# A two-layer channel-mixing kernel: the ring of spread matrices turned, the first tile's tables dealt out otherwise, and ScalarE's spreads split

## The chip, the cores and the metric

The kernel runs on the 8 cores of one Trainium2 chip. Each core has its own eighth of the columns of the image and all of its rows; the cores exchange nothing. The time is the device time of the slowest core, in microseconds (us). Of the kernel before, three runs were timed: 433.19, 433.95 and 434.54 us, median 433.95 us. Its profiled execution took 428.93 us, with a span of 427.1 us from the first to the last instruction on core 0, the slowest.

## The reference

Two layers follow one another on an array `x` of 16 channels by 2048 rows (T) by 2048 columns (S). Each layer mixes the 16 channels of every point (t, s) by a matrix that depends on t and on s:

    ret  = x @ (w + I)                                  # one 16x16 matrix for all
    ret += (x . qw1[t]) qw2[t]  +  x * qdd[t]           # rank 2 and a diagonal, by the row t
    ret += (x . kw1[s]) kw2[s]  +  x * kdd[s]           # rank 2 and a diagonal, by the column s

So a layer is x times a 16x16 matrix Q[t] plus x times a 16x16 matrix K[s], and Q[t] holds w + I as well. The kernel computes it as two products and their sum, in float32.

## The kernel before, in words

**Tiles.** The 128 partitions hold 16 channels, 4 rows ("lanes") and two halves of the image: half x channel x lane. A core works through 4 tiles, each of 128 matrices by rows and 128 by columns. A tile's data lie in two buffers in SBUF, `inner` and `outer`; the `outer` regions of two successive tiles share most of their space.

**Phases.** A tile goes through four phases, each of 32 groups of 4 matrices: `k0` (column matrices of layer 0, from `outer` to `inner`), `q0` (row matrices of layer 0, added into `inner`), `q1` (row matrices of layer 1, from `inner` to `outer`), `k1` (column matrices of layer 1, added into `outer`). TensorE runs two phases at a time, group by group in "rounds" (lines of `rounds`): first `k0` of tile 0 alone, then for each tile `q0` with `q1` three groups behind it, then `k1` with the next tile's `k0` one group behind it, and at the end `k1` of tile 3 alone. A round of two phases has 16 matmuls of 64 rows by 64 columns. `k0` and `q0` use the ring `own`, whose products go to the same half of the partitions; `q1` and `k1` use the ring `swap`, whose products go to the other half.

**Spreads.** A 16x16 matrix must act on 4 lanes, so it is spread to 64x64 with zeros between the lanes. Tables `k_table` and `q_table` hold entries as [partition, layer, matrix, 16]; a ring buffer holds the spread form of a step of 16 matrices, [partition, 2 buffers, 16 matrices, 16 channels, 4 lanes], 1024 numbers per partition. A spread on VectorE is one instruction: the table broadcast over lanes, times a mask of 4 lanes in PSUM (`spread_all`, L483 in the profile). Every second step of the ring `swap` is spread by ScalarE, in four instructions of 256 numbers, one for each lane (L530). A spread must wait until its table part is there (`table_wait`) and until TensorE has done with the buffer (`ready_to_spread`); it is issued after the first group of each step (`next_spreads`, `if n % STEP_GROUPS: return []`), in the queue of the engine that also copies products out of PSUM. VectorE adds the products of `q0` and `k1` (L514), ScalarE copies those of `k0` and `q1` (L543). PSUM gives 7 banks, one for each group in flight.

**Tables.** A table step is built from its factors in four or five element-wise instructions (`make`: L287, L294, L297, L301, L306), each from a loaded buffer of factors. VectorE builds three "first" steps (`DIRECT = 4`: steps 0, 2 and 3 of the first `k0`, used at once) and four "pieces". GpSimd builds the first step 1 and all 32 steps of `q_table`, 16 for tiles 0 and 1, 16 for tiles 2 and 3. A piece is the column matrices of one layer and one block of 128, each partition holding some; `save` writes it to a scratch array in HBM (`columns`, L372) and `load_columns` (L379) reads it back spread over the partitions. The block of columns changes between tiles 0 and 1 and between tiles 2 and 3.

**Order.** SyncE issues all loads and stores but one in one order written out by hand: the first tile's 16 chunks of x (512 KB each, two groups of `k0`) with factors between them; then for each tile `load_table(tile, "k1")`, the remaining factors with the first 6 chunks of the next tile, `load_table(tile + 1, "k0")`, and then one store of a chunk at a time, each followed by the load of a chunk of the next tile into the space that it left. VectorE builds its later items after groups of the first `k0` that `MAKES` names.

Of the kernel before, what the change touches and what calls it, by code (L numbers as in the profile page):

```python
# [10 lines left out]
P = 128  # L11
# [30 lines left out]
DIRECT = 4  # L42
MAKES = {4: 3, 12: 4, 16: 5, 20: 6}
EARLY_CHUNKS = 4
# [9 lines left out]
def build(nc, x, base, q_factors, k_factors, out):  # L54
# [56 lines left out]
    def first_matrix(tile, ph, s):  # L111
        return SIDE - STEP * (s + 1) if backwards(tile, ph) else STEP * s

    items = {
        "dve": [("first", 0), ("piece", (0, 0)), ("first", 2), ("first", 3)] + [
            ("piece", (layer, bl)) for layer, bl in ((1, 0), (0, 1), (1, 1))],
        "pool": [("first", 1)] + [("rows", (s, layer, r)) for s in range(LANE_SETS) for r in range(STEPS)
                                  for layer in range(LAYERS)],
    }

    with ExitStack() as ctx:
# [8 lines left out]
        ring = {s: sb(f"ring_{s}", [P, RINGS, STEP, M, LANES]) for s in streams}  # L130
# [11 lines left out]
        sizes = {"factors": DEPTHS["dve"] * STEP * FACTORS, "diag": STEP * M, "pieces": 2 * STEP * M, "ident": P}  # L142
# [6 lines left out]
        pieces = early_part("pieces").rearrange("p (i r n) -> p i r n", i=2, r=STEP)  # L149
        factors = {"dve": early_part("factors").rearrange("p (i r f) -> p i r f", i=DEPTHS["dve"], r=STEP), "pool": pool_factors}  # L150
        dve_diag = early_part("diag").rearrange("p (r n) -> p r n", r=STEP)
# [43 lines left out]
        def piece_at(i):  # L195

            return sum(kind == "piece" for kind, _ in items["dve"][:i])

        def built_by(b, kind, what):
            return built[b], items[b].index((kind, what)) + 1  # L200
# [34 lines left out]
        def table_wait(eng, tile, ph, s):  # L235
            if ph[0] == "q":
                eng.wait_ge(*built_by("pool", "rows", (TILES[tile][0], LAYER[ph], s)))
            elif (tile, ph) == (0, "k0") and s < DIRECT:
                eng.wait_ge(*built_by("pool" if s == 1 else "dve", "first", s))
            else:  # L240
                part = first_matrix(tile, ph, s) * 2 // SIDE
                direct = (LAYER[ph], part) == (0, 0)
                eng.wait_ge(k_loaded[LAYER[ph]][part], (k_loads(tile) - direct) * 16)
# [22 lines left out]
        def make(eng, b, i):  # L266
# [9 lines left out]
            elif kind == "piece":  # L276
                entries = pieces[:, piece_at(i) % 2, :, :]
# [368 lines left out]
```

## Time and profile before

| | us |
|---|---|
| timed runs, median (lowest to highest) | 433.95 (433.19 to 434.54) |
| profiled execution | 428.93 |
| its span, core 0 | 427.1 |
| spans of all cores | 416.7 to 427.1 |
| busy in the span: PE / DVE / ACT / POOL | 320.8 / 290.9 / 216.5 / 126.0 |
| phases on core 0: first `k0` | 11 to 60.9 |
| `q0`/`q1` of tiles 0, 1, 2, 3 | 60.9 to 108.1, 160.3 to 202.0, 254.7 to 298.8, 347.0 to 388.1 |
| `k1`/`k0` between them | 108.1 to 160.3, 202.0 to 254.7, 298.8 to 347.0 |
| `k1` of tile 3, last stores | 388.1 to 417.2, 417.2 to 427.1 |

PE is TensorE's matmuls, PEld its weight loads, DVE VectorE, ACT ScalarE, POOL GpSimd, SPq the queue of SyncE that issues DMAs. In a row of instructions the form is out<-in, partitions x elements, and "x32" the count.

### The profile page before, as it was taken

Reading aid. Unit: us, or ns where it says so; the run is one execution under the profiler, and the core shown is the slowest. Engines: PE = TensorE matmul, PEld = TensorE weight load, DVE = VectorE, ACT = ScalarE, POOL = GpSimd, SP = SyncE. Lnnn points to the kernel's source line nnn. Section 1 sums busy time; section 2 is a strip of 40 time slices with the busy share of each in tenths; the row PEclk is TensorE's granted clock in tenths of the full one; section 3 lists DMA queues with packets and bytes.
Section 4 is the critical chain, followed back from the end, with each engine's and each line's share of the span. In section 5 each row is a group of like instructions: output and inputs, shape, how many; then the busy total and the mean of one; then the engine's idle time right before and its main releaser. Section 6 shows DMA issues by size and latency. Waiting matters only on the chain.

```text
span 427.1 us, 18250 instructions; the slowest of 8 cores (416.7 to 427.1 us)
## 1 busy us (share of the span) xinstructions
PE 320.8 (75%) x8248; PEld 300.8 (70%) x8248; DVE 290.9 (68%) x386; ACT 216.5 (51%) x386; POOL 126.0 (30%) x170
## 2 busy tenths in 40 slices
PE   7575789767975877987946669399956796989990
PEld 7565688656874776977845568398845685879990
DVE  4726449647864749696965469478975775987880
ACT  1233467455744534676843437367844544774420
POOL 2533778994000000999154367000000000000000
PEclk9989999898989869899999999989998998999997
DMA  7999995381599978554799997700699992003998
GB/s 152 251 244 263 293 320 143 121 243 61 128 285 306 308 215 236 147 159 130 188 309 312 300 334 231 228 5 3 156 288 313 301 270 66 4 3 85 250 249 209
DMA packets 84700, 86.58 MB, mean 203 GB/s; under 512 B 12560, under 2 KB 79120, under 8 KB 84624
## 3 DMA queue, kind: packets, MB, share of 16 engines
q1 hardware_dynamic: 83584, 85.14, 70.3%
q8 instruction: 65, 1.06, 1.0%
q10 hardware_dynamic: 1040, 0.29, 0.3%
q14 instruction: 11, 0.09, 0.1%
HBM read 50.81 MB, written 34.60 MB: 200 GB/s over the span
## 4 chain that ended last, share of the span: by engine, by line
PE 41%; DMA 19%; issue 13%; DVE 10%; SPq 7%; POOL 7%; ACT 1%; POOLq 0%; DVEq 0%
PE prod L587 41%; DMA outer<-x_tiles 9%; DMA pool_factors<-q_factors 5%; DVE ring_own L483 3%; SPq L363 3%; DVE inner L514 2%; POOL pool_factors L287 2%; DVE outer L514 2%; DMA out_tiles<-outer 2%; POOL q_table L301 2%; SPq L351 2%; POOL q_table L306 1%; DMA columns<-outer 1%; DMA outer<-k_factors 1%; POOL q_table L294 1%
## 5 line engine op out<-in xcount | busy, mean ns | idle before, releaser
L587 PE MATMUL prod<-outer,ring_own 64*64 64x128 f32 x4096 | 268.9, 284 | 53.8 <-issue 22.5
L587 PE MATMUL prod<-inner,ring_swap 64*64 64x128 f32 x4096 | 264.4, 283 | 40.4 <-DMA outer<-x_tiles 27.6
L587 PEld LDWEIGHTS prod<-outer,ring_own 64*64 64x64 f32 x4096 | 246.0, 139 | 64.6 <-issue 38.3
L587 PEld LDWEIGHTS prod<-inner,ring_swap 64*64 64x64 f32 x4096 | 244.8, 138 | 49.3 <-issue 34.5
L543 ACT ACTIVATE inner<-prod 128x512 f32<-128x512 f32 x128 | 75.4, 599 | 111.5 <-PE prod L587 111.3
L514 DVE TENSOR_TENSOR outer<-prod,outer 128x512 f32<-128x512 f32 x128 | 85.9, 688 | 60.2 <-PE prod L587 59.7
L514 DVE TENSOR_TENSOR inner<-prod,inner 128x512 f32<-128x512 f32 x128 | 83.8, 686 | 29.4 <-PE prod L587 28.5
L543 ACT ACTIVATE outer<-prod 128x512 f32<-128x512 f32 x128 | 73.6, 601 | 59.1 <-PE prod L587 58.9
L287 POOL TENSOR_TENSOR pool_factors<-pool_factors 128x512 f32<-128x512 f32 x33 | 35.1, 1063 | 133.2 <-DMA pool_factors<-q_factors 123.6
L483 DVE TENSOR_TENSOR ring_own<-k_table,mask 128x1024 f32<-128x1024 f32 x32 | 38.8, 1212 | 13.3 <-DMA k_table<-columns 7.4
L483 DVE TENSOR_TENSOR ring_own<-q_table,mask 128x1024 f32<-128x1024 f32 x32 | 38.8, 1212 | 9.7 <-POOL q_table L306 7.9
L530 ACT ACTIVATE ring_swap<-k_table,same_e 128x256 f32<-128x256 f32 x64 | 36.5, 726 | 14.5 <-PE prod L587 14.5
L530 ACT ACTIVATE ring_swap<-q_table,same_e 128x256 f32<-128x256 f32 x64 | 37.5, 754 | 8.6 <-POOL q_table L306 4.3
L297 POOL TENSOR_TENSOR pool_factors<-pool_factors 128x256 f32<-128x256 f32 x33 | 25.6, 776 | 0.0
L301 POOL TENSOR_TENSOR q_table<-q_table,base_sb 128x256 f32<-128x256 f32 x32 | 24.1, 754 | 0.0
L306 POOL TENSOR_TENSOR q_table<-pool_factors,q_table 128x256 f32<-128x256 f32 x32 | 22.3, 697 | 4.6
L294 POOL TENSOR_TENSOR q_table<-same_m,pool_factors 128x256 f32<-128x256 f32 x32 | 21.1, 659 | 0.0
L483 DVE TENSOR_TENSOR ring_swap<-q_table,mask 128x1024 f32<-128x1024 f32 x16 | 19.4, 1212 | 1.1 <-POOL q_table L306 1.0
L483 DVE TENSOR_TENSOR ring_swap<-k_table,mask 128x1024 f32<-128x1024 f32 x16 | 19.4, 1211 | 0.0
L287 DVE TENSOR_TENSOR outer<-outer 128x512 f32<-128x512 f32 x7 | 5.1, 724 | 7.7 <-DMA outer<-k_factors 7.7
L562 PE MATMUL prod<-outer 128*128 128x128 f32 x56 | 7.9, 312 | 1.5 <-POOL outer L464 1.5
L562 PEld LDWEIGHTS prod<-outer 128*128 128x128 f32 x56 | 7.7, 227 | 1.5 <-POOL outer L464 1.5
(22 smaller groups left out, 18.5 us busy)
## 6 DMA issues: line engine op xcount, KB each, us to landing
outer<-x_tiles SPq DMA_DIRECT2D x64, 512.0 KB, 7.8
out_tiles<-outer SPq DMA_DIRECT2D x128, 256.0 KB, 5.8
pool_factors<-q_factors SPq DMA_DIRECT2D x32, 280.0 KB, 6.9
k_table<-columns SPq DMA_DIRECT2D x11, 512.0 KB, 9.1
columns<-outer SPq DMA_DIRECT2D x8, 128.0 KB, 6.3
outer<-k_factors SPq DMA_DIRECT2D x6, 140.0 KB, 6.6
outer<-k_factors SPq DMA_DIRECT2D x3, 280.0 KB, 9.5
outer<-k_factors ACTq DMA_DIRECT2D x1, 280.0 KB, 4.9
```

The source lines that it names most:

```text
L287: eng.tensor_tensor(second, second, first, ALU.mult).then_inc(multiplied_out[b], 1)
L294: eng.tensor_tensor(diag, same[:, :].rearrange("p (o n) -> p o n", o=1).broadcast_to([P, STEP, M]), of_diag, ALU.mult).then_inc(multiplied ...
L297: eng.tensor_tensor(rest, second[:, :, 0, :], second[:, :, 1, :], ALU.add).then_inc(summed[b], 1)
L301: eng.tensor_tensor(diag, diag, base_sb[:, layer, :].rearrange("p (o n) -> p o n", o=1).broadcast_to([P, STEP, M]), ALU.add).then_inc(summ ...
L306: eng.tensor_tensor(entries, rest, diag, ALU.add).then_inc(built[b], 1)
L363: sp.dma_start(there[h * HALF:(h + 1) * HALF], outer[half * HALF:(half + 1) * HALF, first:first + CHUNK_PAIRS, :, :].rearrange("p a t w -> ...
L483: dve.tensor_tensor(*spread_all(stream, at, mask)).then_inc(filled[stream]["dve"], 1)
L514: dve.tensor_tensor(there, products(*group), there, ALU.add).then_inc(dve_evac, 1)
L530: last = act.activation(ring[stream][:, at % RINGS, :, :, e], table_of(*streams[stream][at]), ACT.Copy, scale=same_e[:, e:e + 1])
L543: act.activation(tile_of(*group), products(*group), ACT.Copy).then_inc(act_evac, 1)
L562: pe.matmul(prod[:, j % BANKS, 0, :], ident, ident, start=True, stop=True)
L587: last = pe.matmul(prod[there * HALF:(there + 1) * HALF, bank(*group), j, :], ring[stream][rows, at % RINGS, one - first_matrix(tile, ph, ...
```

## The change

The ring buffers become [partition, 2 buffers, 16 channels, 4 lanes, 16 matrices]: the matrices are innermost. The numbers in a spread are the same; what TensorE loads as weights for one matrix are 64 numbers that lie 64 bytes apart, where they were adjacent. Both kinds of spread now write adjacent numbers, and read the table with a step of 64 bytes from one number to the next.

VectorE builds two "first"/piece items at the start and then four steps of `q_table` (steps 0 and 3 of both layers) in place of two firsts and three pieces; GpSimd builds the other twelve steps of tile 0, then the three later pieces, then the 16 steps of tiles 2 and 3. `DIRECT` is 2: steps 2 and 3 of the first `k0` come by way of `columns`. The pieces are built in `k_table`'s space of layer 1, so the table for `k1` of tile 0 is loaded after all pieces are saved. The saves of three pieces and that load move behind the first chunks of tile 1. ScalarE's four instructions of a spread are issued after three groups of a step (one, two, one) and no longer all after the first.

```
-DIRECT = 4
-MAKES = {4: 3, 12: 4, 16: 5, 20: 6}
-EARLY_CHUNKS = 4
+DIRECT = 2
+SHARES = {0: ((0,),), 1: ((1, 2),), 2: ((3,),)}
+MAKES = {4: 2, 8: 3, 12: 4, 16: 5}
+EARLY_CHUNKS = 3
...
+    pieces = [(0, 0), (1, 0), (0, 1), (1, 1)]
+    by_vector = (0, 3)
     items = {
-        "dve": [("first", 0), ("piece", (0, 0)), ("first", 2), ("first", 3)] + [
-            ("piece", (layer, bl)) for layer, bl in ((1, 0), (0, 1), (1, 1))],
-        "pool": [("first", 1)] + [("rows", (s, layer, r)) for s in range(LANE_SETS) for r in range(STEPS)
-                                  for layer in range(LAYERS)],
+        "dve": [("first", 0), ("piece", (0, 0))] + [
+            ("rows", (0, layer, r)) for r in by_vector for layer in range(LAYERS)],
+        "pool": [("first", 1)] + [
+            ("rows", (0, layer, r)) for r in range(STEPS) if r not in by_vector for layer in range(LAYERS)] + [
+            ("piece", piece) for piece in pieces[1:]] + [
+            ("rows", (s, layer, r)) for s in range(1, LANE_SETS) for r in range(STEPS) for layer in range(LAYERS)],
...
-        ring = {s: sb(f"ring_{s}", [P, RINGS, STEP, M, LANES]) for s in streams}
+        ring = {s: sb(f"ring_{s}", [P, RINGS, M, LANES, STEP]) for s in streams}
...
-            shape = [P, STEP, M, LANES]
+            shape = [P, M, LANES, STEP]
             return (ring[stream][:, at % RINGS, :, :, :],
-                    table_of(*streams[stream][at]).rearrange("p j (n o) -> p j n o", o=1).broadcast_to(shape),
-                    of_e[:, :].rearrange("p (a b e) -> p a b e", a=1, b=1).broadcast_to(shape), ALU.mult)
+                    table_of(*streams[stream][at]).rearrange("p j (n o) -> p n o j", o=1).broadcast_to(shape),
+                    of_e[:, :].rearrange("p (a e b) -> p a e b", a=1, b=1).broadcast_to(shape), ALU.mult)
...
             def load_columns(tile, ph, part, lo, hi):
-                sp.wait_ge(saved[piece_at(items["dve"].index(("piece", (layer, bl))))], 32)
+                sp.wait_ge(saved[pieces.index((layer, bl))], 32)
+                if (tile, ph) == (0, "k1"):
+                    for n in range(len(pieces)):
+                        sp.wait_ge(saved[n], 32)
...
             load_x(0, 3)
             save(0)
+            load_factors(sp, "pool", 2)
             load_x(0, 4)
-            load_factors(sp, "pool", 2)
+            load_factors(sp, "dve", 2)
             load_x(0, 5)
+            load_columns(0, "k0", 0, DIRECT * STEP, SIDE // 2)
+            load_columns(0, "k0", 1, SIDE // 2, SIDE)
...
             for tile in range(len(TILES)):
-                if new_table(tile):
-                    if tile:
-                        wait_phase_spread(sp, tile - 1, "k1")
+                if tile and new_table(tile):
+                    wait_phase_spread(sp, tile - 1, "k1")
                     load_table(tile, "k1")
...
                     for n in range(sent, free):
                         load_x(tile + 1, coming[n])
+                    if tile == 0:
+                        for n in range(1, len(pieces)):
+                            save(n)
+                        load_table(tile, "k1")
                     if new_table(tile + 1):
                         wait_phase_spread(sp, tile, "k0")
                         load_table(tile + 1, "k0")
...
-                    for e in range(LANES):
-                        last = act.activation(ring[stream][:, at % RINGS, :, :, e], table_of(*streams[stream][at]),
+                    for e in lanes:
+                        last = act.activation(ring[stream][:, at % RINGS, :, e, :],
+                                              table_of(*streams[stream][at]).rearrange("p j n -> p n j"),
                                               ACT.Copy, scale=same_e[:, e:e + 1])
...
-                for group in some:
-                    for stream, at in next_spreads(*group):
-                        spread(stream, at)
+                for tile, ph, n in some:
+                    for stream, at in next_spreads(tile, ph, n - n % STEP_GROUPS):
+                        for lanes in SHARES.get(n % STEP_GROUPS, ()):
+                            spread(stream, at, lanes)
...
-                                ring[stream][rows, at % RINGS, one - first_matrix(tile, ph, n // STEP_GROUPS), :, :]
+                                ring[stream][rows, at % RINGS, :, :, one - first_matrix(tile, ph, n // STEP_GROUPS)]
```

## Rows read from the trace of the kernel before

**Rows 1.** Windows: stretch, us; busy of PE, PEld, DVE, ACT, POOL; clock, DMA, GB/s.
```profile
60.90:108.10 47.20, 36.77 (x1031) 34.36 (x1029) 33.83 (x44) 26.91 (x50) 36.30 (x49) 0.93 0.49 147
...
298.80:347.00 48.20, 34.67 (x1028) 31.93 (x1026) 34.29 (x44) 26.92 (x49) 0.00 (x0) 0.96 0.91 272
347.00:388.10 41.10, 34.76 (x1028) 32.81 (x1026) 32.60 (x43) 26.45 (x50) 0.00 (x0) 0.96 0.18 46
388.10:417.20 29.10, 28.38 (x502) 28.13 (x498) 24.66 (x35) 9.04 (x17) 0.00 (x0) 1.00 0.86 221
```

**Rows 2.** Waits in 347:388.1, q phase of tile 3: total us, times, longest.
```profile
DVE inner L514 <- PE prod L587: 7.5, 7, 4.7
PE prod L587 <- issue: 5.6, 4, 3.6
```

**Rows 3.** Timeline of DVE, 361 to 368: start, us, instruction, count.
```profile
361.19 1.21 DVE L483 TENSOR_TENSOR ring_own<-q_table,mask 128x1024 f32<-128x1024 f32 x1
362.32 2.66 DVE L514 TENSOR_TENSOR inner<-prod,inner 128x512 f32<-128x512 f32 x4
364.90 1.21 DVE L483 TENSOR_TENSOR ring_own<-q_table,mask 128x1024 f32<-128x1024 f32 x1
```

**Rows 4.** Timeline of ACT, same stretch.
```profile
361.95 0.60 ACT L543 ACTIVATE outer<-prod 128x512 f32<-128x512 f32 x1 [0.28 <-PE prod L587]
362.83 0.60 ACT L543 ACTIVATE outer<-prod 128x512 f32<-128x512 f32 x1 [0.28 <-PE prod L587]
363.32 2.36 ACT L530 ACTIVATE ring_swap<-q_table,same_e 128x256 f32<-128x256 f32 x4
```

**Rows 5.** Waits in 298.8:347, `k1` of tile 2 with `k0` of tile 3.
```profile
DVE outer L514 <- PE prod L587: 14.4, 16, 2.9
PE prod L587 <- DMA outer<-x_tiles: 11.8, 8, 2.8
...
PEld prod L587 <- ACT inner L543: 7.5, 7, 1.9
```

**Rows 6.** Groups by line and shape: busy us, mean ns, idle before.
```profile
L543 ACT ACTIVATE inner<-prod 128x512 f32<-128x512 f32 x128 | 75.4, 599 | 111.5 <-PE prod L587 111.3
L543 ACT ACTIVATE outer<-prod 128x512 f32<-128x512 f32 x128 | 73.6, 601 | 59.1 <-PE prod L587 58.9
...
L483 DVE TENSOR_TENSOR ring_own<-q_table,mask 128x1024 f32<-128x1024 f32 x32 | 38.8, 1212 | 9.7 <-POOL q_table L306 7.9
L530 ACT ACTIVATE ring_swap<-q_table,same_e 128x256 f32<-128x256 f32 x64 | 37.5, 754 | 8.6 <-POOL q_table L306 4.3
```

**Rows 7.** Same view: the four reductions of the 128x128 identity at the start.
```profile
L490 DVE TENSOR_REDUCE mask<-outer 128x4 f32<-128x128 f32 x1 | 0.4, 374 | 0.0
L488 DVE TENSOR_REDUCE same_e<-outer 128x4 f32<-128x128 f32 x1 | 0.4, 367 | 0.0
...
L486 DVE TENSOR_REDUCE both_m<-outer 128x32 f32<-128x128 f32 x1 | 0.3, 286 | 1.5 <-POOL outer L464 1.5
L492 DVE TENSOR_REDUCE same_m_of_piece<-outer 128x16 f32<-128x128 f32 x1 | 0.3, 275 | 0.0
```

**Rows 8.** Timeline of PEld in a q phase.
```profile
163.32 0.16 PEld L587 LDWEIGHTS prod<-outer,ring_own 64*64 64x64 f32 x2
163.36 0.14 PEld L587 LDWEIGHTS prod<-inner,ring_swap 64*64 64x64 f32 x2
163.43 0.17 PEld L587 LDWEIGHTS prod<-outer,ring_own 64*64 64x64 f32 x2
```

**Rows 9.** Waits in 0:61, the first `k0`.
```profile
PE prod L587 <- DMA outer<-x_tiles: 17.8, 11, 2.7
```

**Rows 10.** Timeline of POOL: the last step of tile 0's row table, and the next item.
```profile
93.34 1.06 POOL L287 TENSOR_TENSOR pool_factors<-pool_factors 128x512 f32<-128x512 f32 x1
...
95.67 0.74 POOL L301 TENSOR_TENSOR q_table<-q_table,base_sb 128x256 f32<-128x256 f32 x1
...
97.39 1.05 POOL L287 TENSOR_TENSOR pool_factors<-pool_factors 128x512 f32<-128x512 f32 x1
```

**Rows 11.** Timeline of DVE at that time.
```profile
97.28 1.22 DVE L483 TENSOR_TENSOR ring_own<-q_table,mask 128x1024 f32<-128x1024 f32 x1 [2.22 <-POOL q_table L306]
...
101.12 1.21 DVE L483 TENSOR_TENSOR ring_own<-k_table,mask 128x1024 f32<-128x1024 f32 x1
```

**Rows 12.** DMA issues of the page: KB each, median us from issue to landing.
```profile
k_table<-columns SPq DMA_DIRECT2D x11, 512.0 KB, 9.1
columns<-outer SPq DMA_DIRECT2D x8, 128.0 KB, 6.3
```

More of the change, by code:

```diff
@@ L193, in wait_phase_spread, with built_by, piece_place @@
                 eng.wait_ge(*filled_by(stream, at))
-        def piece_at(i):
-            return sum(kind == "piece" for kind, _ in items["dve"][:i])
-        def built_by(b, kind, what):
+        def built_by(kind, what):
+            b = next(b for b in items if (kind, what) in items[b])
             return built[b], items[b].index((kind, what)) + 1
+        def piece_place(piece):
+            first = pieces.index(piece) * STEP
+            return k_table[:, 1, first:first + STEP, :]
         def base_of(tile):
@@ L236, in table_wait @@
             if ph[0] == "q":
-                eng.wait_ge(*built_by("pool", "rows", (TILES[tile][0], LAYER[ph], s)))
+                eng.wait_ge(*built_by("rows", (TILES[tile][0], LAYER[ph], s)))
             elif (tile, ph) == (0, "k0") and s < DIRECT:
-                eng.wait_ge(*built_by("pool" if s == 1 else "dve", "first", s))
+                eng.wait_ge(*built_by("first", s))
             else:
                 part = first_matrix(tile, ph, s) * 2 // SIDE
-                direct = (LAYER[ph], part) == (0, 0)
-                eng.wait_ge(k_loaded[LAYER[ph]][part], (k_loads(tile) - direct) * 16)
+                eng.wait_ge(k_loaded[LAYER[ph]][part], k_loads(tile) * 16)
         def table_of(tile, ph, s):
@@ L276, in make @@
             elif kind == "piece":
-                entries = pieces[:, piece_at(i) % 2, :, :]
+                entries = piece_place(what)
             else:
@@ L280, in make @@
                 entries = q_table[:, layer, r * STEP:(r + 1) * STEP, :]
-            diag, rest = (entries, second[:, :, 0, :]) if b == "pool" else (dve_diag, entries)
+            diag, rest = entries, second[:, :, 0, :]
             eng.wait_ge(*factors_there(b, i))
@@ L347, in load_x @@
                 if tile == 1 and c >= CHUNKS - EARLY_CHUNKS:
-                    for n in range(LAYERS * BLOCKS):
-                        sp.wait_ge(saved[n], 32)
+                    sp.wait_ge(built["dve"], len(items["dve"]))
                 first = base_of(tile) + c * CHUNK_PAIRS
@@ L521, in _, with spread @@
                         spread("swap", 0)
[L522 removed]
         @block.scalar
         def _(act):
[L526 removed]
+            def spread(stream, at, lanes=range(LANES)):
                 if spreader(stream, at) == "act":
[L528 to L530 removed]
+                    if lanes[0] == 0:
+                        ready_to_spread(act, stream, at)
+                    for e in lanes:
+                        last = act.activation(ring[stream][:, at % RINGS, :, e, :],
+                                              table_of(*streams[stream][at]).rearrange("p j n -> p n j"),
                                               ACT.Copy, scale=same_e[:, e:e + 1])
[L532 removed]
+                    if lanes[-1] == LANES - 1:
+                        last.then_inc(filled[stream]["act"], 1)
             load_factors(act, "dve", 1)
```

51 lines of the change are left out of this document (19 added, 32 removed).

## The prediction

> **What bounds the kernel now.** I read the windows by phase first, then the waits inside two of them, then the timeline of single engines. The span has three kinds of stretch.
>
> The q phases (two row phases at once, four times, 41 to 47 us). In the last of them VectorE is busy 32.6 of 41.1 us and the DMA engines 0.18 of the time [rows 1]; of VectorE's idle time 7.5 us is put down to TensorE, and 4.7 of it is one wait, in a stretch where TensorE itself stands still without a recorded reason ("issue", 5.6 us in all) [rows 2]. Between such holes VectorE never pauses: a spread takes 1.13 us of its queue (362.32 less 361.19), and four additions 2.58 us, 0.645 each [rows 3]. Eight rounds hold eight additions and three spreads (two of the ring own, one of the ring swap, as its second goes to ScalarE): 8 x 0.645 + 3 x 1.13 = 8.55 us, 1.07 us a round. Where nothing holds TensorE up, ScalarE's copies follow at 0.88 us (362.83 less 361.95) [rows 4], which is TensorE's own pace. So VectorE sets the pace of the q phases, TensorE could go 0.19 us a round faster.
>
> The k phases (`k1` beside the next tile's `k0`, three times). In 298.8 to 347.0 the DMA engines are busy 0.91 of the time at 272 GB/s [rows 1], and TensorE waits 11.8 us for chunks of x; its weight loads wait 7.5 us for ScalarE's copies, and VectorE waits 14.4 us for TensorE [rows 5]. Transfers bind here, with VectorE busy 34.3 of 48.2 us.
>
> The ends. The first `k0` waits for x (17.8 us, eleven times) [rows 9]; the last `k1` is TensorE alone, 28.4 of 29.1 us, with VectorE at 24.7 [rows 1]. In the q phase of tile 0 VectorE also waits for GpSimd's row table, last at 97.28 by 2.22 us [rows 11], so this phase takes 47.2 us and not 41.
>
> **The ring on VectorE.** The spread writes adjacent numbers before and after. It read each table entry four times running and adjacent entries after that; now each of the 1024 reads is 64 bytes from the last. The trace has this engine reading SBUF in steps: two of the four reductions of the identity read 128 numbers 16 bytes apart (374 and 367 ns), two read the same 128 adjacent (286 and 275 ns) [rows 7]. Mean against mean that is 90 ns, 0.70 ns a number; smallest against largest difference 0.63 to 0.77. Over 1024 numbers it gives 0.72 us (0.65 to 0.79), a spread of 1.93 us where it was 1.21 [rows 6]. The bound from below is nothing at all: both engines that copy out of PSUM do it at one speed whether successive numbers lie side by side or 512 bytes apart (in `k0` the pairs of an output come from two matrices, in `q1` they don't: 599 and 601 ns [rows 6]). I take 0.72, since the reductions are the same engine, the same memory and the same direction, and the copies read another memory.
>
> The Trainium skill speaks against this edit too, on the page "Vector Engine (DVE) Microarchitecture Reference", section 5.2 "Measured stream behaviour on trn2": a port keeps its full rate only while numbers come in adjacent pairs. One source that hops at every number costs 1.73 ns a number where 1.054 is normal, and by that the spread would gain 0.69 us; rows 7 agree. The same table gives 2.5 ns for a step of 24 words, and if our 16 words behaved so, an estimate would be 1.48 us more a spread, twice the price taken here; no row tells which.
>
> There are 32 spreads like the one of rows 6 in the ring own from each table, and 16 in the ring swap from each: 96, so 69 us more work in all. Where it falls:
> - A q phase has 12. Eight rounds become 8.55 + 3 x 0.72 = 10.7 us, 1.34 a round. Twelve add 8.6 us; about 1 us goes into idle time that is not TensorE's hole. +7.5 us each for tiles 1 to 3: +22.5.
> - A k phase has 12 too, +8.6 us on 34.3 busy of 48.2. VectorE has 13.9 us idle, but stores and the loads behind them wait for its additions, in bursts. I let two thirds be absorbed: +3 each, +9. Ends of this: 0 and +8.
> - The first `k0` is paced by x and the last `k1` by TensorE: 8 and 4 spreads, nearly all hidden; +1.
> - The q phase of tile 0 comes below.
>
> **The ring on ScalarE.** One of its four instructions takes 754 ns for 256 numbers written 16 bytes apart [rows 6]; copies of 512 numbers with short adjacent runs take 601. Before, the writes stepped, now the reads do. If either costs the same, nothing changes; if only writes cost, an instruction falls below 600 ns. I take no change: VectorE's reads show the price for reads. Splitting the four takes a block of 2.1 us (363.32 to the next copy) out of the copies' way. In a k phase that gives back part of the 7.5 us [rows 5] that chunks of x then mostly take; -2 us for all three, nothing in q phases, where ScalarE is behind VectorE's pace anyway.
>
> **The ring on TensorE.** Weight loads come in fours, two of each ring, every 0.11 us [rows 8]; each float32 matrix needs two such records, so one matrix of both rings and halves takes 0.22 us and a round four of those, the 0.88 above. Now each load reads 64 numbers 64 bytes apart. From below: nothing, if a load runs beside the matmul before it, as the pace shows today. From above: 0.70 ns a number [rows 7] is 45 ns a load; if the loads of the two rings stand in line for the same half of the partitions, the four in 0.22 us become 0.22 + 4 x 0.045 = 0.40, a round 1.6 us. I take nothing: records of the two rings start together today, so they need not be in line, and a load then has 0.11 us for itself. The upper end counts in the range.
>
> **The tables of tile 0.** GpSimd takes 4.05 us for a row step (97.39 less 93.34) [rows 10], back to back. With 12 steps in place of 16 it ends tile 0's table 4 x 4.05 = 16 us before 97.2, at 81; a q phase at 1.34 a round asks for the last step at about 61 + 24 x 1.34 = 93, so the GpSimd waits are gone. VectorE makes as many instructions in the first `k0` as before (7 x 4 or 2 x 4 + 4 x 5, 28 both), while it waits for x.
>
> What is late next is the column table. Three pieces follow on GpSimd, each a row step less one instruction of 0.74, 3.3 us [rows 10]: ready at 91. The last save lands 6.3 later, the `k1` table is loaded only then and takes 9.1 [rows 12], and tile 1's `k0` table stands behind it on SyncE's queue: about 106 to 109, less a few us as these queues are empty at that time; I take 105. VectorE wants it after group 28 of `q0`, 61 + 28 x 1.34 + 1 = 99.5, and waits some 5.5 us, with its additions, and so TensorE's banks, behind the wait. Before, the same spread went off at 101.12 without a wait [rows 11]. Then 1.9 us and six rounds: the phase ends near 114, +6. Without the wait it would be +2.
>
> In the first `k0` steps 2 and 3 now wait for HBM and back. TensorE stands still some 6 us after group 8, and gains it back, as it needs 0.9 us a group and chunks of x come every three; the bytes ahead of the last chunk are the same. Nothing, or +2 if the last chunk comes late. The smaller scratch space (`EARLY_CHUNKS`) and the moved saves are off the path.
>
> **Sum.** 22.5 + 9 + 1 - 2 + 6 = +36.5 us. The profiled execution took 428.9 and would take 465; the timed median is 433.95, 5.0 above it, and the same +36.5 on it gives 470 us. The forecast is 470.
>
> **Rivals.**
> - *Reads in steps are free (faster).* For it: the copies out of PSUM [rows 6]. Against it: rows 7. Then VectorE's spread stays at 1.21 and ScalarE's falls under 0.6. The q phase of tile 0 loses its GpSimd waits (-5) but keeps part of the table wait (+3, since it then asks at 95); q phases -1 each, k phases -1 to -2 each. About 426 us.
> - *Free reads, and the table wait decides.* As above, but the `k1` and `k0` tables come at 108: +13 at group 28, against -5: 432 to 437 us. It decides when the wait is longer than about 8 us.
> - *Weight loads become the bound.* Rounds of two phases at 1.6 us in place of 1.34: four q phases of 35 rounds +9 each, three k phases of 33, part of it covered, +6 each: 470 + 36 + 18 = 524; at half that price 497. The Trainium skill's page "Advanced Engine Details and Errata", section "SBUF Cachelines", has a penalty for any engine when every access falls in another line of 16 bytes; no row shows it for weights.
> - *A step of 64 bytes costs twice one of 16.* Spreads of 2.65 us: eight rounds 8.55 + 3 x 1.44 = 12.9, 1.6 a round, as dear as the weights' case: about 510.
>
> **Chances.** Forecast 0.60, its own range 452 to 487 (price 0.65 to 0.79 a spread, k phases 0 to +8 each). Free reads 0.20; free reads with the wait deciding 0.05; weights 0.10; the dearer step 0.05. A measurement of this kernel can tell a change of about 0.3% from none. Faster takes 0.18 of the first rival; same 0.03, from both free-read cases (432.7 to 435.3); slower the rest, 0.79. The range reaches down into the free-read case and up to the half-price case of the weights: 425 to 495.
>
> **What would show it.** Right: VectorE's spread rows near 1.9 us, its share in q phases near 0.95, q phases of 48 to 50 us, matmul and weight-load means as before, one wait of VectorE for `k_table` near 100 us. Wrong: spread rows at 1.21; weight loads well over 140 ns; rounds at 0.88 on ScalarE's copies in a q phase; k phases that grow as much as q phases, which would mean that VectorE's idle time there hides nothing.

## The result, and the profile after

| | before | after |
|---|---|---|
| timed runs, median (lowest to highest), us | 433.19 (428.56 to 434.54, 5 runs) | 455.39 (452.99 to 459.35, 5 runs) |
| profiled execution / its span, us | 428.93 / 427.1 | 457.6 / 455.8 (core 1) |
| spans of all cores, us | 416.7 to 427.1 | 443.9 to 455.8 |

The ratio is 1.061, with a 95% interval of 1.0535 to 1.069. The medians lie 22 us apart. The ratio compares only executions in which no die of the chip was slowed down, and makes it 26; 36.5 were forecast.

First the groups by line and shape, as in [rows 6]: busy us, mean ns of one, idle time before.

```profile
L489 DVE TENSOR_TENSOR ring_own<-q_table,mask 128x1024 f32<-128x1024 f32 x32 | 61.4, 1918 | 2.3 <-PE prod L595 2.3
L535 ACT ACTIVATE ring_swap<-q_table,same_e 128x256 f32<-128x256 f32 x64 | 45.6, 744 | 0.0
L595 PEld LDWEIGHTS prod<-outer,ring_own 64*64 64x64 f32 x4096 | 258.2, 187 | 75.8 <-DVE ring_own L489 33.7 <-ACT outer L550 23.6 <-issue 18.1
```

VectorE's spread went from 1212 to 1918 ns, as forecast (1.93 us). ScalarE's instruction did not change (754 to 744). A weight load's record went from 139 to 187 ns.

The windows of core 1, as in [rows 1]: the first and the last `k1`/`k0` phase, the q phases of tiles 1 and 3, the `k1` at the end.

```profile
114.80:168.70 53.90, 39.27 (x1038) 36.63 (x1036) 42.25 (x44) 28.49 (x49) 2.15 (x3) 0.94 0.88 259
168.70:214.90 46.20, 34.20 (x1020) 32.02 (x1018) 42.50 (x45) 28.41 (x49) 39.74 (x53) 1.00 0.53 159
...
319.40:372.10 52.70, 38.70 (x1038) 35.97 (x1036) 42.40 (x44) 28.58 (x49) 0.00 (x0) 0.94 0.84 247
372.10:417.70 45.60, 35.70 (x1018) 32.88 (x1016) 40.17 (x43) 28.38 (x49) 0.00 (x0) 1.00 0.15 42
417.70:447.70 30.00, 29.23 (x506) 28.82 (x502) 26.17 (x35) 10.42 (x17) 0.00 (x0) 1.00 0.84 219
```

In the last q phase VectorE is busy 40.2 of 45.6 us (0.88, where it was 0.79 and 0.95 was forecast), in the last k phase 42 of 53 where it was 34 of 48. The waits of the last q phase, 372.1 to 417.7 (total us, times, longest), to hold against [rows 2]:

```profile
PEld prod L595 <- DVE ring_own L489: 5.0, 4, 1.4
DVE inner L519 <- PE prod L595: 4.1, 6, 1.2
...
PE prod L595 <- DVE inner L519: 3.7, 3, 1.2
PE prod L595 <- ACT outer L550: 3.6, 4, 1.4
PEld prod L595 <- ACT outer L550: 3.3, 3, 1.6
```

TensorE now waits for VectorE, as forecast, and also for ScalarE, which was not.

Single cores differ by up to 12 us, so I worked out the mean length of each phase over the eight cores from the traces, and with it how long VectorE sat idle in it. A phase ends with the last addition or copy of its products. The idle time, in brackets, is counted up to VectorE's last addition of the phase; what follows it is TensorE finishing the phase that runs behind. "Ring alone" and "split alone" are the experiments `ring_only` and `split_only` below. All in us:

| phase | before | ring alone | split alone | after |
|---|---|---|---|---|
| first `k0`, from the start | 62.1 | 60.6 | 61.3 | 60.4 |
| q, tile 0 | 47.3 (12.1) | 48.1 (5.1) | 49.3 (13.6) | 49.9 (6.5) |
| q, tile 1 | 41.7 (5.2) | 45.7 (3.0) | 42.4 (7.2) | 47.2 (4.1) |
| q, tile 2 | 43.3 (8.2) | 46.5 (4.2) | 44.9 (9.8) | 48.2 (5.6) |
| q, tile 3 | 39.0 (4.8) | 43.6 (2.9) | 41.4 (7.3) | 46.5 (5.6) |
| three k phases, sum | 153.1 (47.8) | 157.0 (28.8) | 155.7 (49.7) | 161.0 (32.5) |
| last `k1` and stores | 37.5 | 37.8 | 37.2 | 38.3 |
| sum | 423.9 | 439.4 | 432.2 | 451.5 |

Each column is one execution. `weights_only` below does the same work as the kernel before and can't be told from it by its time; its sum is 420.3, with single phases up to 0.9 us and the first `k0` 1.7 us away from the first column. Smaller differences than these say nothing by themselves.

The trace holds a record of every matmul, so I could also take, for each standstill of TensorE at the start of a round (over 0.25 us from the start of the last matmul before to the start of the next), the ends of all that the code makes this round wait for, and see which came last. In the median the last one ends 0.10 us (a spread of ScalarE) or 0.15 us (an addition of `q0`) before TensorE goes on. Sum of these standstills, mean of the cores, us:

| last before TensorE goes on | before | ring alone | split alone | after |
|---|---|---|---|---|
| the addition of the group of `q0` that `q1` is to read | 14.8 | 37.5 | 13.7 | 28.6 |
| another addition (its bank of PSUM) | 3.2 | 10.8 | 2.4 | 7.1 |
| the last instruction of ScalarE's spread | 4.6 | 1.2 | 31.6 | 29.0 |
| a spread of VectorE | 0 | 0.9 | 0 | 14.9 (first `k0`) |
| chunks of x, and no wait of the code | 54.0 | 43.7 | 47.0 | 30.5 |

These two tables carry most of what follows.

### The profile page after: what moved, and what is told of

It is laid out like the page before. It is cut to its first block, busy times and chain, and to the rows that moved or that the text cites. A ratio compares the mean times of both kernels' runs of the same rounds, so it can differ in the third digit from the quotient of the medians.

```text
span 455.8 us, 18231 instructions; the slowest of 8 cores (443.9 to 455.8 us)
## 1 busy us (share of the span) xinstructions
PE 332.4 (73%) x8248; PEld 313.7 (69%) x8248; DVE 360.7 (79%) x386; ACT 230.1 (50%) x386; POOL 122.4 (27%) x162
## 4 chain that ended last, share of the span: by engine, by line
PE 36%; issue 17%; DVE 16%; DMA 15%; ACT 9%; SPq 6%; DVEq 0%
PE prod L595 36%; DMA outer<-x_tiles 10%; DVE ring_own L489 7%; ACT ring_swap L535 5%; SPq L364 4%; DVE inner L519 3%; ACT outer L550 3%; DVE outer L519 2%; DMA k_table<-columns 2%; DVE outer L291 1%; DMA outer<-k_factors 1%; SPq L352 1%; DMA columns<-k_table 1%; ACT inner L550 1%; DVE ring_swap L489 1%
## 5 line engine op out<-in xcount | busy, mean ns | idle before, releaser
L595 PE MATMUL prod<-outer,ring_own 64*64 64x128 f32 x4096 | 277.1, 288 | 69.1 <-ACT outer L550 23.0
L595 PEld LDWEIGHTS prod<-outer,ring_own 64*64 64x64 f32 x4096 | 258.2, 187 | 75.8 <-DVE ring_own L489 33.7
L595 PE MATMUL prod<-inner,ring_swap 64*64 64x128 f32 x4096 | 272.7, 285 | 43.9 <-DMA outer<-x_tiles 21.4
L595 PEld LDWEIGHTS prod<-inner,ring_swap 64*64 64x64 f32 x4096 | 253.6, 186 | 55.6 <-ACT inner L550 25.2
L489 DVE TENSOR_TENSOR ring_own<-k_table,mask 128x1024 f32<-128x1024 f32 x32 | 61.0, 1908 | 12.0 <-DMA k_table<-columns 12.0
L489 DVE TENSOR_TENSOR ring_own<-q_table,mask 128x1024 f32<-128x1024 f32 x32 | 61.4, 1918 | 2.3 <-PE prod L595 2.3
L535 ACT ACTIVATE ring_swap<-k_table,same_e 128x256 f32<-128x256 f32 x64 | 44.4, 733 | 14.1 <-PE prod L595 14.1
L535 ACT ACTIVATE ring_swap<-q_table,same_e 128x256 f32<-128x256 f32 x64 | 45.6, 744 | 0.0
L489 DVE TENSOR_TENSOR ring_swap<-q_table,mask 128x1024 f32<-128x1024 f32 x16 | 31.1, 1945 | 0.0
L489 DVE TENSOR_TENSOR ring_swap<-k_table,mask 128x1024 f32<-128x1024 f32 x16 | 30.6, 1913 | 0.0
L296 POOL TENSOR_TENSOR q_table<-same_m,pool_factors 128x256 f32<-128x256 f32 x28 | 19.2, 685 | 40.2 <-DVE ring_own L489 40.2
```

The costliest lines, as they stand in the source:

```text
L296: eng.tensor_tensor(diag, same[:, :].rearrange("p (o n) -> p o n", o=1).broadcast_to([P, STEP, M]), of_diag, ALU.mult).then_inc(multiplied ...
L489: dve.tensor_tensor(*spread_all(stream, at, mask)).then_inc(filled[stream]["dve"], 1)
L535: last = act.activation(ring[stream][:, at % RINGS, :, e, :], table_of(*streams[stream][at]).rearrange("p j n -> p n j"), ACT.Copy, scale= ...
L595: last = pe.matmul(prod[there * HALF:(there + 1) * HALF, bank(*group), j, :], ring[stream][rows, at % RINGS, :, :, one - first_matrix(tile ...
```

## The experiments

All against the kernel before on the same chip; ratios with their 95% interval.

**`ring_only`: the ring turned, nothing else.**

```
-        ring = {s: sb(f"ring_{s}", [P, RINGS, STEP, M, LANES]) for s in streams}
+        ring = {s: sb(f"ring_{s}", [P, RINGS, M, LANES, STEP]) for s in streams}
...
-                                ring[stream][rows, at % RINGS, one - first_matrix(tile, ph, n // STEP_GROUPS), :, :]
+                                ring[stream][rows, at % RINGS, :, :, one - first_matrix(tile, ph, n // STEP_GROUPS)]
```

> The kernel before with nothing changed but the ring: matrices innermost, weights 64 bytes apart, VectorE and ScalarE read the tables in steps of 64 bytes and write adjacent numbers. Theory (the reads in steps are what costs): VectorE's spreads at 1.91 us as in the changed kernel, ScalarE's at 730 to 750 ns, and most or all of the +22 us of the whole change: 450 to 460 us, ratio 1.04 to 1.07. Rival (the tables of tile 0 or the split make it slower): spreads at 1.91 us too, but a ratio under 1.03, as VectorE's idle time hides most of it.

445.6 us, ratio 1.036 (1.027 to 1.0445). It costs some 15 us, about three fifths of the loss; the theory had wanted a ratio of 1.04 to 1.07, so something else costs too. Spreads 1914 to 1932 ns. By the phase table VectorE's idle time took up 19 us in the k phases and 8 in the q phases of tiles 1 to 3.

**`weights_only`: only the weights are read 64 bytes apart.** The ring is written as before and TensorE reads every sixteenth number, so its weights are the wrong ones; work and waits are the same.

```
-                                ring[stream][rows, at % RINGS, one - first_matrix(tile, ph, n // STEP_GROUPS), :, :]
-                                .rearrange("p n e -> p (n e)"), cols, start=True, stop=True)
+                                ring[stream][rows, at % RINGS, :, :, :].rearrange("p a b c -> p (a b c)").rearrange(
+                                    "p (n j) -> p n j", j=STEP)[:, :, one - first_matrix(tile, ph, n // STEP_GROUPS)], cols, start=True, stop=True)
```

> The kernel before, with both kinds of spread and the ring as before, but TensorE takes as the weights of one matrix 64 numbers of the same ring buffer that lie 64 bytes apart. So the weights are the wrong numbers, and only the time counts. Theory (a weight load gets longer but still lies beside the matmul before it): the mean weight load goes from 139 to about 187 ns as in the changed kernel, ScalarE's copies in a q phase still follow at 0.88 us, time the same within 0.5%. Rival (weights bind): ratio 1.02 or more, copies never closer than 1 us.

Ratio 0.998 (0.991 to 1.005). Groups by line and shape:

```profile
L587 PEld LDWEIGHTS prod<-outer,ring_own 64*64 64x64 f32 x4096 | 260.7, 188 | 43.0 <-issue 33.1 <-DVE ring_own L483 5.4 <-DMA outer<-x_tiles 2.2
L483 DVE TENSOR_TENSOR ring_own<-q_table,mask 128x1024 f32<-128x1024 f32 x32 | 38.8, 1212 | 10.7 <-POOL q_table L306 5.8 <-PE prod L587 4.9
```

The load's record is 49 ns longer, near the 45 of the prediction's upper bound, and costs no time: it runs beside the matmuls. That rival falls.

**`write_step`: the ring turned, but the spreads read the table adjacent and write with the step.**

```
-            return (ring[stream][:, at % RINGS, :, :, :],
+            return (ring[stream][:, at % RINGS, :, :, :].rearrange("p n e j -> p j n e"),
```

> The kernel before with the turned ring (weights 64 bytes apart), but VectorE and ScalarE walk through it matrix by matrix: they read the table in adjacent numbers as before and write each number 64 bytes from the last. It tells what a step costs on the write side. Theory (a step costs the same on whichever side it stands): VectorE's spread 1.85 to 2.0 us, ScalarE's instruction 730 to 760 ns, time within 1% of the kernel with the turned ring alone. Rival (only reads in steps cost VectorE): spread 1.21 us and the time of the kernel before.

Ratio 1.036 (1.027 to 1.044), like `ring_only`: the step costs VectorE the same on the side that reads and on the side that writes. ScalarE's instruction doesn't tell the two apart either (772 ns here, 743 in `ring_only`).

```profile
L483 DVE TENSOR_TENSOR ring_own<-q_table,mask 128x1024 f32<-128x1024 f32 x32 | 60.6, 1894 | 5.6 <-POOL q_table L306 3.6 <-PE prod L588 2.0
L530 ACT ACTIVATE ring_swap<-q_table,same_e 128x256 f32<-128x256 f32 x64 | 38.1, 772 | 4.8 <-POOL q_table L306 4.8
```

**`turned_in_q`: the ring turned in `q0` and `q1` alone, as before in `k0` and `k1`.**

```
+            if streams[stream][at][1][0] == "q":
+                shape = [P, M, LANES, STEP]
```

> The kernel before with the turned layout in the steps of q0 and q1 alone (48 of VectorE's 96 spreads at 1.92 us, the other 48 at 1.21). Theory (VectorE sets the pace of q phases, and in k phases idle time hides most): q phases 3 to 5 us longer each as with the ring turned throughout, k phases as before, some 11 of the 15 us: ratio 1.022 to 1.03. Rival (the cost falls evenly wherever the spreads are): half of it, ratio 1.018 or less.

Ratio 1.028 (1.019 to 1.036): about three quarters of the ring's cost is in the q phases, near what the phase table has (12.6 of 15.5 us). The rival, half of the cost and a ratio of 1.018 or less, falls.

**`old_ring`: the changed kernel with the ring of before.** What is left are the tables and the split.

> The changed kernel with the ring alone put back: tables dealt out anew and ScalarE's spreads split stay, weights and table reads are adjacent again. Theory (only the ring costs): spreads at 1.21 us, the q phase of tile 0 shorter than in the kernel before (GpSimd's waits gone), 425 to 433 us, ratio 0.98 to 1.0. Rival (tables or split cost): ratio 1.01 or more even with the old ring. The forecast of the prediction had a wait for the column table near group 28 of the first q0: with the faster spreads VectorE asks for it near 95 us and the tables of the changed kernel landed at 99.7, so a wait of some 5 us should be seen here.

Four runs, 431.13 to 442.41 us, too uneven for a ratio, so I took the two parts one by one. Its median is 1.4% above that of the kernel before: the rival, not the theory, but less than the 2.5% that the two parts below give together. Whether they fully add up without the turned ring stays open. Its trace has the wait that the prediction forecast in the first q phase (VectorE, core 1; 6.4 us on core 0):

```profile
92.62 2.05 DVE L519 TENSOR_TENSOR inner<-prod,inner 128x512 f32<-128x512 f32 x3
97.93 1.22 DVE L489 TENSOR_TENSOR ring_own<-k_table,mask 128x1024 f32<-128x1024 f32 x1 [3.25 <-DMA k_table<-columns]
```

**`tables_only`: the tables of tile 0 dealt out otherwise, nothing else** (the diff ahead of the prediction without its lines on `ring` and `SHARES`).

> The kernel before with the tables of tile 0 dealt out anew (and the orders of loads and saves that go with it), the ring and ScalarE's spreads as before. Theory: the first q phase is 3 to 5 us shorter than in the kernel before, with a wait of about 3 us for the column table near 95 us in place of GpSimd's; total 426 to 431 us, ratio 0.99 to 1.0. Rival (the tables cost): the first k0 or the first q phase longer than before, ratio over 1.005.

Ratio 0.998 (0.993 to 1.003). The wait for the column table is there, here on core 0 in the first q phase (total us, times, longest):

```profile
DVE ring_own L488 <- DMA k_table<-columns: 7.1, 1, 7.1
```

It stands in place of GpSimd's: over the cores VectorE waits 5.1 to 8.1 us for the column table, where it waited 6.9 to 8.7 us for GpSimd. So the first q phase did not become 3 to 5 us shorter, as the theory expected. It is 1.9 us longer (mean of the cores, 49.2 against 47.3), the k phase behind it 3.3 longer (54.1 against 50.8), and the first `k0` is 4.0 shorter (58.1 against 62.1). These shifts inside the run cancel in the total; what makes the first `k0` shorter was not tested.

**`split_only`: ScalarE's four instructions issued after three groups, nothing else.**

```
+SHARES = {0: ((0,),), 1: ((1, 2),), 2: ((3,),)}
...
-                for group in some:
-                    for stream, at in next_spreads(*group):
-                        spread(stream, at)
+                for tile, ph, n in some:
+                    for stream, at in next_spreads(tile, ph, n - n % STEP_GROUPS):
+                        for lanes in SHARES.get(n % STEP_GROUPS, ()):
+                            spread(stream, at, lanes)
```

> The kernel before with ScalarE's four instructions of a spread issued after three groups (one, two, one) and nothing else changed. Theory A (the split costs a little: the last of the four comes two groups later, and the copies behind each piece come later too): TensorE's waits for ScalarE's copies in q phases grow from under 1 us a phase to 3 to 6 us, 431 to 436 us, ratio 1.0 to 1.012. Theory B (the split helps, as the prediction had it): k phases lose part of their 7.5 us of waits for copies, ratio 0.99 to 1.0.

441.95 us where the kernel before took 428.5: ratio 1.027 (1.019 to 1.034). That is above what either theory expected, and the prediction had the sign wrong: it put the split at -2 us, and it costs 11. ScalarE in the last q phase, core 1, shows how:

```profile
373.61 0.60 ACT L546 ACTIVATE outer<-prod 128x512 f32<-128x512 f32 x1 [0.28 <-PE prod L591]
374.10 0.78 ACT L532 ACTIVATE ring_swap<-q_table,same_e 128x256 f32<-128x256 f32 x1
374.66 0.65 ACT L546 ACTIVATE outer<-prod 128x512 f32<-128x512 f32 x1
375.22 1.26 ACT L532 ACTIVATE ring_swap<-q_table,same_e 128x256 f32<-128x256 f32 x2
376.27 0.63 ACT L546 ACTIVATE outer<-prod 128x512 f32<-128x512 f32 x1
376.80 0.74 ACT L532 ACTIVATE ring_swap<-q_table,same_e 128x256 f32<-128x256 f32 x1
377.33 0.63 ACT L546 ACTIVATE outer<-prod 128x512 f32<-128x512 f32 x1
```

and TensorE's weight loads at that time:

```profile
375.79 0.13 PEld L591 LDWEIGHTS prod<-inner,ring_swap 64*64 64x64 f32 x1
377.60 0.17 PEld L591 LDWEIGHTS prod<-outer,ring_own 64*64 64x64 f32 x2 [1.69 <-ACT outer L546]
```

The last quarter ends at 377.54 (376.80 and 0.74) and TensorE goes on at 377.60. The row names a copy (`outer`, L546), but the copies around it end at 376.90 and 377.96, and neither fits. Counted from the records, the round that begins here is group 15 of `q0` with group 12 of `q1`, the first of a step that ScalarE spread. TensorE runs ahead of the copies, so it asks for a step's weights when ScalarE is still groups behind. With the four in one block they followed the first copy at once and ended 2.85 us after it began (362.83 to 365.68, [rows 4]); here it took from 373.61 to 377.54, 3.9 us. That is 1.1 us later in this instance. Over all `q1` phases and cores, from the start of the first copy to the end of the last quarter, the median went from 2.85 to 4.54 us, for each of the four steps of a phase that ScalarE spreads; the standstills for it went from 4.6 to 31.6 us over the seven stretches with two phases.

**`ring_and_split`: these two together, the tables as before.**

> The kernel before with the ring turned and ScalarE's spreads split, the tables as before. If the parts add up, this is the turned ring (1.036) plus what the split costs by itself. If the split costs more once VectorE's spreads are long (TensorE's waits for ScalarE were 3.6 to 7.7 us a q phase in the changed kernel), the ratio is 1.05 or more, that of the whole change (1.06), and well over the product of the two alone.

456.99 us, ratio 1.067 (1.062 to 1.072). The two alone give 1.036 x 1.0268 = 1.064: they add up, and leave nothing for the tables that the intervals could tell (the whole change is at 1.061, 1.0535 to 1.069).

**`two_and_two`: the split again, with a smaller delay.**

```
+SHARES = {0: ((0, 1),), 1: ((2, 3),)}
```

> The kernel before, with ScalarE's four instructions of a spread issued two after the first group of a step and two after the second; the ring, the tables and all else as before. Theory A, the last quarter comes too late: TensorE may run up to three and a half rounds ahead of the copies, so it asks for the ring buffer early. Where ScalarE is back to back, the last of the four ends 2.65 us after the first copy begins when all four follow it, 3.2 with two and two, and 3.75 with one, two, one. The one-two-one split raised TensorE's waits for ScalarE's last quarter from 4.7 to 31.6 us over the execution and the time by 2.7%. With half the lateness about half of that: ratio 1.009 to 1.017, and such waits of 14 to 20 us. Theory B, the cost is that copies and spreads alternate on ScalarE, whatever the lateness: ratio 1.025 or more. Theory C, the cost comes only once the last quarter waits for the third group's copy: ratio 1.000 to 1.005.

Ratio 1.0058 (1.0009 to 1.011). The standstills for ScalarE's last instruction fell to 12.9 us, a little under what theory A expected, and the cost to a fifth, where half was expected. Theory B falls, as copies and spreads still alternate. Theory A has the direction, with its size too large; C, up to 1.005, is not excluded by the interval. The cost rises faster than the delay: the same median from first copy to last quarter is 3.42 us here, 0.57 above the kernel before where the split in three has 1.69, a third of the delay for a fifth of the cost.

**Can the mechanism be turned round? `act_more`: three of four steps of the ring swap in `q1` on ScalarE.**

```
+        if stream == "swap" and streams[stream][at][1] == "q1":
+            return "act" if at % 4 else "dve"
```

> The kernel before, with three of every four steps of the ring swap spread by ScalarE in the q1 phases (steps 0 and 4 stay on VectorE), one of two in k1 as before. Theory A, VectorE sets the pace of the q phases: sixteen rounds then hold 16 additions of 0.645 us and 5 spreads of 1.13 us on VectorE, 1.00 us a round where it was 1.07, and ScalarE has 16 copies of 0.55 and 3 spreads of 2.1, 0.94 us a round. Some 2.3 us less in each of four q phases, 9 in all, of which waits for ScalarE's later spreads take back a third to all: ratio 0.985 to 1.0. Theory B, what sets the pace is TensorE's wait for whichever engine is late with a block: ScalarE's blocks of 2.1 us come half again as often, ratio 1.0 to 1.015.

Ratio 0.998 (0.994 to 1.003), at the end of the expected range where it can't be told from none.

**`pool_late`: VectorE's share of the ring swap on GpSimd, once its tables are done.**

```
+        if stream == "swap" and at % 2 == 0 and at >= pool_from:
+            return "pool"
...
+            for at in range(pool_from, len(streams["swap"]), 2):
+                ready_to_spread(pool, "swap", at)
+                pool.tensor_tensor(*spread_all("swap", at, same_e)).then_inc(filled["swap"]["pool"], 1)
```

> The kernel before, with VectorE's share of the ring swap given to GpSimd from step 4 of q1 of tile 2 on, when its tables are done; one instruction of 1024 numbers each, with the mask in SBUF. GpSimd takes 1.06 us for 512 numbers of such a product and 0.74 for 256, so about 1.7 us for 1024, once in eight rounds. Theory A, VectorE sets the pace of the q phases: in the last one a round falls from 1.07 to 0.93 us, 4 to 5 us less there, 1 to 2 less at the end of the one before, little in the k phase between: ratio 0.983 to 0.992. Theory B, GpSimd and VectorE get in each other's way in SBUF, or GpSimd's spread takes over 4 us and comes late: spreads and additions of VectorE lengthen, ratio 1.0 to 1.02.

427.72 us where before took 429.5, ratio 0.992 (0.987 to 0.998): the one version here that the measurement tells from the kernel before on the fast side.

```profile
L475 POOL TENSOR_TENSOR ring_swap<-q_table,same_e 128x1024 f32<-128x1024 f32 x6 | 11.4, 1893 | 57.8 <-PE prod L594 57.8
L490 DVE TENSOR_TENSOR ring_own<-q_table,mask 128x1024 f32<-128x1024 f32 x32 | 38.8, 1212 | 10.5 <-POOL q_table L310 7.4 <-PE prod L594 3.1
```

GpSimd takes 1.89 us for a spread. That VectorE's spreads stay at 1.21 says nothing about the two engines side by side, as on no core did a spread of VectorE run at the same time as one of GpSimd's. VectorE's additions did: those that lay wholly inside a spread of GpSimd took 687 ns, the others 689, so theory B falls as far as they show it. The last q phase falls from 39.0 to 37.8 us, the one before from 43.3 to 41.3 (means of the cores; `weights_only` has 38.4 and 42.5): less than the 4 to 5 us that 0.14 us a round would give.

**`together`: `tables_only`, `act_more` ahead of step 4 of `q1` of tile 2, and `pool_late`.**

> The old ring and ScalarE's spreads in one piece, with the tables of the first tile dealt out as in the changed kernel, GpSimd's share of the ring swap from step 4 of q1 of tile 2 on, and three of four steps of q1 on ScalarE before that. If the three add up as they measured alone (0.9982, 0.9924 and, for three tiles of four, 0.9988), the ratio is 0.989 (0.98 to 0.998), 425 us where the kernel before takes 429.5. The rival: the q phases of the earlier tiles hang on GpSimd's row table and on transfers, so shortening VectorE's rounds there only moves the wait, and the ratio is that of GpSimd's share alone or worse: 0.992 to 1.0.

425.09 us median where before took 431.77, ratio 0.996 (0.989 to 1.004). Whether the three add up or GpSimd's share does it alone stays open: the interval holds both, and no change as well.

## Why the prediction held, and where it did not

**The price of a spread: right.** 0.72 us was read from four reductions of the identity [rows 7]; it measured 0.706 (1918 less 1212), at a step four times as wide. The rivals with free reads and with a dearer step fall with that. The copies that the prediction held against it [rows 6] are both ScalarE's and not of both engines, as it says; VectorE's additions out of PSUM do take the same for both orders (686 and 688 ns in the kernel before), which says nothing of reads in SBUF. The Trainium skill, "Vector Engine (DVE) Microarchitecture Reference", section 5.2, gives 1.73 ns a number for one source that hops 4 KiB at every number and 1.71 for a destination that does, where 1.054 is normal; by that an estimate is 0.69 us more for the spread, and the trace agrees on both sides (0.71 for the read, 0.68 for the write). By its 2.5 ns at a step of 24 words the estimate would have been +1.5 us, and 16 words showed nothing of it.

**The q phases of tiles 1 to 3: right in kind, over-sized.** +22.5 forecast; the ring alone gave +4.0, +3.2 and +4.6, 11.8. With the ring alone a round took 1.28 to 1.44 us on cores 0 and 1 (1.34 forecast), but they had not been at 1.07 before, rather at 1.16 to 1.31, so the base of the step was wrong: I started from VectorE's idle time of core 0 in one phase and let 1 us of it be filled. Over the cores it was idle 5.2, 8.2 and 4.8 us up to its last addition, and 2.2, 4.0 and 1.9 of that went. The holes that I took for TensorE's own ("issue", [rows 2]) were partly slack that a busier VectorE uses: the standstills with no wait behind them went down in the q phases from 3.7 to 1.2 us as those for the addition went up by 22.7.

**The k phases: over-sized too.** +9 forecast, 3.9 measured for the ring. VectorE has 12 longer spreads in each, some 25 us more work in all three, and its idle time took up 20 of 24 us counted over the whole phases (19 up to the last addition), not two thirds. Adding the split, the changed kernel's k phases are 7.9 us longer in all.

**The ends.** +1 forecast, +0.3 to +0.8 measured for the last `k1`; the first `k0` did not lengthen. In the changed kernel TensorE stood still there for VectorE's spreads, 14.9 us where some 6 were forecast (8.7 in `tables_only`), and gained it back from the waits for x, as forecast.

**The q phase of tile 0: the mechanism right, the size not.** +6 forecast, +2.6 measured. GpSimd was done with the pieces at 87.3 and not 91, a save landed in 4.8 us and a table in 7.6 (6.3 and 9.1 in [rows 12]; I had noted that the queues are empty then and took off too little). VectorE asked for the table at 107.6 and not at 99.5, without a wait. On core 1, with the two DMA lines of the page last:

```profile
86.58 0.69 POOL L308 TENSOR_TENSOR k_table<-pool_factors,k_table 128x256 f32<-128x256 f32 x1
107.64 1.89 DVE L489 TENSOR_TENSOR ring_own<-k_table,mask 128x1024 f32<-128x1024 f32 x1
...
k_table<-columns SPq DMA_DIRECT2D x11, 512.0 KB, 7.6
columns<-k_table SPq DMA_DIRECT2D x8, 128.0 KB, 4.8
```

The last of the table had landed at 101.6 on core 1; on other cores the wait was 0 to 4.7 us. With the ring of before, which asks earlier, it is there in full (`tables_only`). So the tables are worth nothing that can be told from noise, alone (0.998) or inside the whole change.

**The split of ScalarE's spreads: the step that failed.** -2 us forecast, +11 measured alone. The prediction read the block of 2.1 us [rows 4] as something in the way of the copies, and reckoned in the q phases only with ScalarE's pace, not with the moment at which the spread is needed. It never asked who waits for the last of the four, and how far ahead that engine is. Nor was there anything to give back in the k phases: the 7.5 us of [rows 5] carry ScalarE's name, but by the ends worked out above ScalarE came last for 0.5 us in the k phases of the kernel before, and the rest of TensorE's standstills there ended with a chunk of x or an addition of VectorE.

**Weights: right to take nothing.** 49 ns more a record, no time (0.998, 0.991 to 1.005). But the prediction had named records well over 140 ns as a sign of being wrong, and they came, at 187: the sign was ill chosen, since a longer record beside a matmul costs nothing here. The Trainium skill's "Advanced Engine Details and Errata", section "SBUF Cachelines", has a penalty when every access falls in another line of 16 bytes: a longer record is there (139 to 188 ns), and the time is not.

**Sum.** The phase table has +27.6 us. Of the forecast's 36.5, the ring outside the first q phase was 32.5 and measured 16 (11.8, 3.9 and 0.3): 16.5 too high. The first q phase was 3.4 too high. The split was 10 too low by the phase table (+8.3 alone), 13 by its ratio. 36.5 less 19.9 and plus 10 to 13 is 27 to 30. So 470 was too high because the prediction let too little of VectorE's idle time be filled, and the error of the split hid part of that. The kind of cost and its price were right, the size of the total was in part luck: two errors of opposite sign stood in it. Had the split cost nothing, the time would have been near the 445.6 us of `ring_only`, under the forecast's own 452 to 487; the full range of 425 to 495 was wide enough for that too.

## What to carry to other kernels

Price a slower instruction at its full length only after filling the engine's idle time, averaged over all cores; here idle time up to the last addition took up two fifths of it in the q phases of tiles 1 to 3, which VectorE sets (8.1 of 19.9 us; half, 11.4 of 23.2, if counted to the end of the phase), and four fifths in the k phases, which transfers set (19 of 23). Before a block of work is cut into shares between other work, ask when its last share is needed: sooner is worth more than smoother, and the consumer may run further ahead than the producer's queue suggests. Where a row names a releaser and several semaphores are waited for, hold the ends of all of them against the moment at which the engine goes on.

## What the runs showed of the hardware

- ScalarE's instruction of 256 numbers takes as long with a step of 64 bytes in what it reads (744 and 733 ns, `q_table` and `k_table`) as with a step of 16 bytes in what it writes (755 and 734 in `split_only`) or of 64 bytes there (772 and 736), and longer than its copy of 512 numbers out of PSUM (600). I had only assumed that the width and the side make no difference. No run has it without any step.
- VectorE's spread at a step of 64 bytes: 1908 to 1945 ns reading, 1894 to 1914 writing, 1210 to 1212 with neither.
- A weight load of 64 numbers 64 bytes apart: 186 to 188 ns in the record in place of 138 to 141, with no effect on the time (`weights_only`, 0.998, 0.991 to 1.005).
- GpSimd's product of 1024 numbers takes 1893 ns, and VectorE's additions beside it stay at 687. In the kernel before, VectorE's spreads that ran beside GpSimd's table instructions for nine tenths of their time or more took 1214 ns, those with none beside them 1211.
